# Merged stage of MLP and gated experts: similarities and gates run two tiles further ahead, with three rooms for finished gates

### What does this kernel compute?

```
q = (hidden_states @ Wq).reshape(b, t, 2, H, RET // 2)
sim = jnp.einsum('btphn,hkpn->pbthk', q, keys)
sc, ix = jax.lax.top_k(sim, KPH)
sx, sy = (sc[0], sc[1])
ixx, ixy = (ix[0], ix[1])
all_sc = (sx[..., :, None] + sy[..., None, :]).reshape(b, t, H, KPH * KPH)
all_ix = (ixx[..., :, None] * NKEYS + ixy[..., None, :]).reshape(b, t, H, KPH * KPH)
scores, pk = jax.lax.top_k(all_sc, KPH)
idx = jnp.take_along_axis(all_ix, pk, axis=-1)
de = down_embed[idx]
ue = up_embed[idx]
w = jnp.einsum('btd,bthkd->bthk', hidden_states, de)
w = jax.nn.silu(w) * jax.nn.softmax(scores, axis=-1)
experts_states = jnp.einsum('bthk,bthkd->btd', w, ue)
mlp = jax.nn.silu(hidden_states @ Wg + bg) * (hidden_states @ Wu + bu) @ Wd + bd
return mlp + experts_states
```

### What was edited?

The loop gets two more passes (LEAD = 2) and is counted by q. Similarities, lists of the best and picks are now of tile q; the MLP's hidden blocks are of tile i = q - 2, and projection, turning, output and `combine` of tile j = i - 4, as before relative to i. On VectorE the sums (tile q - 3) and the gates (tile g = q - 4) keep their distance to the similarities, so both are two tiles further ahead of the MLP and of the output; `weigh` stays with the output. Finished gates get three rooms: two new ones, and the query weights' room `wq_t`, which is read only at the stage's start. Within a pass, VectorE's second `gate` moves ahead of `total`, `shifts` moves behind the fourth `gate`, and ScalarE takes the small exponential (`exp_below`) between its third and fourth large one.

```diff
--- before.py
+++ after.py
@@ -818,6 +818,7 @@
     SIM = 2 * NH * NK
     XW = NH * NX
     LAG = TPC
+    LEAD = 2
     RING = 4
     KEPT = 8
     ORDER = (1, 0, 2, 3)
@@ -838,7 +839,8 @@
         logz = m.sb("logz", [P, 2 * NH])
         both = m.sb("both", [P, NH, FF])
         expd = m.sb("expd", [P, NH, FF])
-        gates = m.sb("gates", [P, FF])
+        own_gates = m.sb("gates", [P, LEAD, FF])
+        gates = [own_gates[:, n, :] for n in range(LEAD)] + [wq_t[:, :, :].rearrange("p g d -> p (g d)")]
         taken = m.sb("taken", [P, 1])
         heads = m.sb("heads_e", [P, 1])
         act_t = m.sb("act_t", [P, ET, P])
@@ -924,7 +926,7 @@
                 if j:
                     pe.wait_ge(weighted_ready, j)
                 for e in range(ET):
-                    mm = pe.transpose(pt[:, e, :], gates[:, e * P:(e + 1) * P], ident[:, :])
+                    mm = pe.transpose(pt[:, e, :], gates[j % len(gates)][:, e * P:(e + 1) * P], ident[:, :])
                 mm.then_inc(turned, 1)
 
             def output(j):
@@ -945,17 +947,19 @@
 
             pe.wait_ge(landed, 16 * LOADS)
             fold_keys()
-            for i in range(NT + LAG + 1):
+            for q in range(NT + LAG + LEAD + 1):
+                i = q - LEAD
                 j = i - LAG
-                if i < NT:
+                if 0 <= i < NT:
                     hidden(i, 0)
                 if j >= 1:
                     combine(j - 1)
                 if 0 <= j < NT:
                     project(j)
-                if i < NT:
+                if 0 <= i < NT:
                     hidden(i, 1)
-                    similar(i)
+                if q < NT:
+                    similar(q)
                 if 0 <= j < NT:
                     turn(j)
                     output(j)
@@ -970,9 +974,10 @@
                     act.wait_ge(h_ready, n)
                 act.activation(sg[:, :], pg[:, :], ACT.Silu, bias=bg[:, f:f + 1]).then_inc(sg_ready, 1)
 
-            def powers_of(k):
+            def powers_of(k, places):
                 act.wait_ge(shift_ready, k // 2 + 1)
-                for n, head in enumerate(ORDER):
+                for n in places:
+                    head = ORDER[n]
                     act.wait_ge(both_ready, k * NH + n + 1)
                     if k:
                         act.wait_ge(gate_ready, (k - 1) * NH + n + 1)
@@ -987,9 +992,11 @@
                          psim[:, 0:NH * NK].rearrange("p (h x) -> p h x", h=NH)[:, :, 0:NX])
                 act.copy(sim[:, i % RING, XW:], psim[:, NH * NK:]).then_inc(sim_kept, 1)
 
-            def logs(pair):
+            def exp_below(pair):
                 act.wait_ge(powers_ready, pair + 1)
                 act.activation(powers[:, :, :], powers[:, :, :], ACT.Exp).then_inc(exp_powers, 1)
+
+            def logs(pair):
                 act.wait_ge(z_ready, pair + 1)
                 act.activation(logz[:, :], z[:, :], ACT.Ln).then_inc(log_ready, 1)
 
@@ -997,23 +1004,29 @@
             act.wait_ge(fold_ready, 1)
             act.copy(wsim[:, :, :], fold[:, :, :]).then_inc(fold_kept, 1)
             act.activation(warm[:, :], bg[:, 0:1], ACT.Silu)
-            for i in range(NT + LAG):
-                j, k = i - LAG, i - LAG + 1
-                if i < NT:
+            for q in range(NT + LAG + LEAD):
+                i, k = q - LEAD, q - LAG + 1
+                j = i - LAG
+                if 0 <= i < NT:
                     hidden(i, 0)
                 if 0 <= j:
                     act.wait_ge(w_ready, j + 1)
                     if j:
                         act.wait_ge(weighted_ready, j)
                     act.activation(act_t[:, :, :], pw[:, :, :], ACT.Silu).then_inc(act_ready, 1)
-                if i < NT:
+                if 0 <= i < NT:
                     hidden(i, 1)
+                pair = q // 2 - 1 if q and q % 2 == 0 and q <= NT else None
                 if 0 <= k < NT:
-                    powers_of(k)
-                if i < NT:
-                    keep_similar(i)
-                if i and i % 2 == 0 and i <= NT:
-                    logs(i // 2 - 1)
+                    powers_of(k, range(NH - 1))
+                if pair is not None:
+                    exp_below(pair)
+                if 0 <= k < NT:
+                    powers_of(k, range(NH - 1, NH))
+                if q < NT:
+                    keep_similar(q)
+                if pair is not None:
+                    logs(pair)
 
         @block.vector
         def _(dve):
@@ -1094,14 +1107,14 @@
 
             def add_heads(j):
                 dve.wait_ge(add_ready, j * 3 + 2)
-                if j:
-                    dve.wait_ge(turned, j)
-                dve.scalar_tensor_tensor(gates[:, :], both[:, 0, :], 1.0, both[:, 2, :], ALU.mult, ALU.add,
+                if j >= len(gates):
+                    dve.wait_ge(turned, j - len(gates) + 1)
+                dve.scalar_tensor_tensor(gates[j % len(gates)], both[:, 0, :], 1.0, both[:, 2, :], ALU.mult, ALU.add,
                                          accum_out=taken[:, :]).then_inc(add_ready, 1)
 
             def add_rest(j):
                 dve.wait_ge(add_ready, j * 3 + 3)
-                last = gates[:, FF - 1:FF]
+                last = gates[j % len(gates)][:, FF - 1:FF]
                 dve.scalar_tensor_tensor(last, last, taken[:, :], heads[:, :], ALU.subtract, ALU.add).then_inc(gates_ready, 1)
 
             def weigh(j):
@@ -1119,49 +1132,51 @@
             dve.wait_ge(landed, 16 * LOADS)
             dve.memset(heads[:, :], float(NH)).then_inc(heads_set, 1)
             dve.wait_ge(heads_set, 1)
-            for i in range(NT + LAG + 1):
-                j, k = i - LAG, i - LAG + 1
-                gating, summing = 0 <= j < NT, 0 <= k < NT
-                odd = i % 2 == 1 and 3 <= i <= NT + 1
+            for q in range(NT + LAG + LEAD + 1):
+                i, g, k = q - LEAD, q - LAG, q - LAG + 1
+                j = i - LAG
+                gating, summing = 0 <= g < NT, 0 <= k < NT
+                odd = q % 2 == 1 and 3 <= q <= NT + 1
                 if gating:
-                    gate(j, 0)
+                    gate(g, 0)
+                    gate(g, 1)
                 if odd:
-                    total(i // 2 - 1)
-                if gating:
-                    gate(j, 1)
-                if odd:
-                    shifts(i // 2 - 1)
-                if i < NT:
+                    total(q // 2 - 1)
+                if 0 <= i < NT:
                     hidden(i, 0)
                 if gating:
-                    add_gates(j, 0, 1)
-                    gate(j, 2)
+                    add_gates(g, 0, 1)
+                    gate(g, 2)
                 if summing:
                     if k:
                         dve.wait_ge(add_ready, 3 * k - 2)
                     dve.wait_ge(sim_kept, k + 1)
                     pair_sums(k, 1)
-                if j >= 1:
+                if 1 <= j <= NT:
                     add(j - 1)
                 if gating:
-                    gate(j, 3)
-                    add_gates(j, 2, 3)
-                    add_heads(j)
-                    add_rest(j)
+                    gate(g, 3)
+                if odd:
+                    shifts(q // 2 - 1)
+                if gating:
+                    add_gates(g, 2, 3)
+                    add_heads(g)
+                    add_rest(g)
                 if summing:
                     pair_sums(k, 0)
                     pair_sums(k, 2)
                     pair_sums(k, 3)
-                if i < NT:
+                if 0 <= i < NT:
                     hidden(i, 1)
-                    lists(i)
-                if 1 <= i <= NT:
-                    pick(i - 1)
-                if i < NT:
-                    pairs(i)
-                if i and i % 2 == 0 and i <= NT:
-                    below_best(i // 2 - 1)
-                if gating:
+                if q < NT:
+                    lists(q)
+                if 1 <= q <= NT:
+                    pick(q - 1)
+                if q < NT:
+                    pairs(q)
+                if q and q % 2 == 0 and q <= NT:
+                    below_best(q // 2 - 1)
+                if 0 <= j < NT:
                     weigh(j)
```

### Where does the old version spend its time?

One profiled execution on the slowest core, in us unless ns is written; L12 is line 12 of the kernel. 1 busy time (PEld: TensorE's weight loads), 2 busy tenths in 40 slices (PEclk: granted clock), 3 DMA queues, 4 the chain that ended last, 5 costly groups with the idle time before them and its releaser, 6 DMA issues. The chain is left out here.

```text
span 2569.7 us, 50804 instructions
## 1 busy us (share of the span) xinstructions
PE 2360.7 (92%) x21394; PEld 1435.0 (56%) x21394; DVE 1807.3 (70%) x2926; ACT 1359.0 (53%) x2241; POOL 333.4 (13%) x191
## 2 busy tenths in 40 slices
PE   6999999999999897899999999879978888888887
PEld 3532222222222374577777777756544878878775
DVE  1878888888886184698999989935977254454555
ACT  3467777777777564455445544542323153434343
POOL 4300000000000014000000000002023433242420
PEclk9999999999999998999999999989989799999998
DMA  6533242232400111000000000010013222223220
GB/s 183 146 56 41 26 51 25 35 42 26 50 1 1 32 50 33 0 1 1 1 1 1 1 1 1 1 39 0 1 71 131 63 80 75 79 93 92 94 85 19
DMA packets 84953, 111.03 MB, mean 43 GB/s; under 512 B 19059, under 2 KB 67830, under 8 KB 82166
## 3 DMA queue, kind: packets, MB, share of 16 engines
q1 hardware_dynamic: 84726, 107.79, 17.7%
HBM read 82.19 MB, written 25.17 MB: 42 GB/s over the span
## 5 line engine op out<-in xcount | busy, mean ns | idle before, releaser
L418 DVE TENSOR_REDUCE top<-scores 128x1 f32<-128x1024 f32 x512 | 602.7, 1218 | 120.8 <-PE scores L254 120.7
L401 ACT ACTIVATE XT<-front 128x512 f32<-128x512 f32 x1024 | 552.8, 600 | 155.5 <-PE front L265 142.9
L254 PE MATMUL scores<-ks,qs 96*128 96x512 bf16 x1024 | 342.8, 382 | 17.7 <-DMA ks<-k_parts 12.8
L265 PE MATMUL front<-qs,ks 99*128 99x512 bf16 x1024 | 348.1, 384 | 10.6 <-DMA qs<-top_rows 6.0
L265 PEld LDWEIGHTS front<-qs,ks 99*128 99x128 bf16 x1024 | 97.8, 97 | 326.6 <-ACT XT L401 237.7
L254 PEld LDWEIGHTS scores<-ks,qs 96*128 96x128 bf16 x1024 | 100.3, 98 | 113.2 <-DMA ks<-k_parts 13.2
L1088 DVE SCALAR_TENSOR_TENSOR both<-both,picks,expd 128x1024 f32<-128x1024 f32 x128 | 162.1, 1277 | 0.0
L1008 ACT ACTIVATE act_t<-pw_e 128x1024 f32<-128x1024 f32 x32 | 32.8, 1026 | 234.6 <-PE pw_e L918 234.6
L1081 DVE TENSOR_TENSOR both<-sim 128x1024 f32<-128x1024 f32 x128 | 150.6, 1219 | 0.0
L2018 POOL TENSOR_SCALAR xb<-hot_d,own_k 128x1024 f32<-128x1024 f32 x32 | 121.4, 3795 | 153.0 <-DMA hot_d<-kept_xt 151.5
L979 ACT ACTIVATE expd<-both,shift 128x1024 f32<-128x1024 f32 x128 | 137.8, 1139 | 3.5 <-DVE both L1081 3.1
(11 more groups left out here) (314 smaller groups left out, 3999.3 us busy)
## 6 DMA issues: line engine op xcount, KB each, us to landing
qs<-q_parts SPq DMA_DIRECT2D x96, 128.0 KB, 5.7
ks<-k_parts SPq DMA_DIRECT2D x96, 128.0 KB, 6.2
expert_slot<-in_b_up SPq DMA_DIRECT2D x4, 2048.0 KB, 8.8
expert_slot<-in_a_up SPq DMA_DIRECT2D x4, 2048.0 KB, 10.5
hot_d<-kept_xt SPq DMA_DIRECT2D x128, 64.0 KB, 2.1
expert_slot<-in_route_down SPq DMA_DIRECT2D x4, 2048.0 KB, 12.0
q_parts<-spare SPq DMA_DIRECT2D x16, 384.0 KB, 3.0
k_parts<-spare SPq DMA_DIRECT2D x16, 384.0 KB, 3.1
```

The source lines that it names most:

```text
L254: mm = pe.matmul(scores[:, slot, half * CH:(half + 1) * CH], qs[0:STACK, u % SLOTS, h, q * P:(q + 1) * P], ks[0:STACK, u % SLOTS, h, half ...
L265: pe.matmul(scores_t[:, n % BANKS, :], ks[0:ROWS, u % SLOTS, h, kb * P:(kb + 1) * P], qs[0:ROWS, u % SLOTS, h, qh * CH:(qh + 1) * CH], sta ...
L401: act.activation(probs[:, t % DEPTH, h, :], scores_t[:, n % BANKS, :], ACT.Exp, scale=float(HD) ** -0.5).then_inc(probs_ready, 1)
L418: dve.tensor_reduce(top[:, n % TOPS:n % TOPS + 1], scores[:, slot, :], AX.X, ALU.max).then_inc(job_read, 1)
```

### What were the times without the change?

| what | value |
|---|---|
| median of 3 runs | 2572.57 us (2563.98 to 2573.71) |
| profiled execution: time, span | 2571.63 us, 2569.7 us |
| PE (TensorE matmul) busy | 2360.7 us (92%) |
| DVE (VectorE) busy | 1807.3 us (70%) |
| ACT (ScalarE) busy | 1359.0 us (53%) |
| POOL (GpSimd) busy | 333.4 us (13%) |
| mean granted TensorE clock | 0.965 |

### What was predicted before the run?

The prediction took TensorE to bound the steady part; 11 to 12 us back in the drain and 11 us more in the fill sum to near zero, giving 2572 us, 8 times in 10 between 2562 and 2583.

### What happened to the run time?

The kernel now needs 0.55% more time.

The changed kernel took 2585.61 us (median; 2582.66 to 2587.83) against 2572.45 us of the kernel before in the same comparison: 13.2 us more, a ratio of 1.0055 with a 95% interval of 1.0037 to 1.0073. The prediction had no change, 2572 us, with 2583 us as the top of its range.

The account below looks back on a forecast made before the run.

Parts of the forecast that it names:

- The steady part: Middle of the stage: TensorE bounds it, busy 200.00 of 200 us, and a pass of 19.94 us stays what it was.
- The drain: Stage's end: 8 us back from waits and lower clock, 3.5 us from two passes losing similarities, 11 to 12 in all.
- The fill: Stage's start: lone similarities and four passes, 6.5 + 9 + 13 + 17 + 17 = 62 to 63 us, 11 more than before.
- that bubble: In the fill, the wait at the first logarithms, 4.28 us, said to stay.
- slower case: Lower clock in first full passes (+5 us), steady passes 0.4 us longer on 26 tiles (+10 us): 2588 us; slower 0.09.

### Why was the prediction wrong?

The prediction was no change, 2572 us within 2562 to 2583; the kernel took 2585.61 us, 13.2 us more than before (ratio 1.0055, 1.0037 to 1.0073). It named the mechanism, gating work of VectorE moved from the end of the stage, where TensorE waits for it, to its start, where TensorE waits for it too, and mis-sized one of the two: it put the loss at the start at 11 us, and 22.4 were measured.

**The main cause.** The change lets VectorE's gates and the similarities run two tiles ahead of TensorE's outputs. This lead puts the gating work of tiles 0 and 1 into two passes at the start of the stage in which TensorE has only hidden blocks and a similarity to compute, and it puts two lone similarities ahead of the first hidden block. The way from the stage's first matmul to its first projection grew from 55.17 to 77.56 us (+22.39), and the rest of the stage shrank from 613.95 to 603.19 (-10.76): +11.63 us, out of the 13.2. Of the 22.39, 7.07 are the later start of the first hidden block behind the lone similarities, 13.42 the four longer passes up to the first full one, and 1.90 the lower clock at the start of that one. With the gates of just those two tiles almost left out, the changed kernel's ratio to the kernel before fell from 1.0055 to 1.0010 (0.9998 to 1.0022), and the two passes fell from 17.95 and 19.61 us to 13.23 and 15.60, which is 8.73 of the 13.42; the 1.90 shrank to 0.10. The same cut in the kernel before changed nothing (1.0000, 0.9985 to 1.0014). With leads of 0, 1, 2 and 3 tiles the first hidden block came after 3.54, 8.49, 10.62 and 16.22 us and the first projection after 55.04, 65.36, 77.56 and 93.16 us.

**The steady part: right.** The prediction said that TensorE bounds it and that a pass stays as it is. It took 19.94 us before and after, with TensorE busy 200 of 200 us.

**The drain: right in size, with half of its reason.** The prediction had 11 to 12 us back at the stage's end; the part from the first projection to the end gave 10.76. Of this, 7.6 us are the last four passes, 14.83, 13.14, 11.36 and 11.35 us long where they were 14.97, 16.48, 13.30 and 13.53, and 2.7 us the two passes ahead of them, which lost similarities; the forecast had 8 and 3.5. The forecast put the 8 down to waits and to the lower clock. It was the waits alone: in the last four passes TensorE was idle for 9.8 us before and 3.2 after, and its granted clock was 0.97 in both. With a lead of one tile 7.25 us of it were there already, so the second tile of lead adds 3.5 us of gain, against 12.2 us more up to the first projection.

**The fill: this step failed.** For the start of the stage, up to where TensorE has a full pass, the prediction summed 62 to 63 us and compared with 51.60 us, for a loss of about 11. The measured loss was 22.4. Three things were missing:

- 3.4 us, the comparison itself. The 62 to 63 us ended where the first full pass begins; the 51.60 us ended at the first projection, which comes 3.43 us into that pass. Like for like, it was 48.2 us.
- 6.2 us, passes estimated too short. The terms were 6.5 for the lone similarities and 9, 13, 17 and 17 for four passes; the trace after has 7.1 (the first hidden block 10.62 us behind the stage's first matmul in place of 3.55) and 9.7, 14.4, 17.9 and 19.6. The largest miss is the last, where VectorE, on top of its work, waits 2.80 us for the MLP's activation, which stands on ScalarE behind the second pair's logarithms and table loads. The prediction had counted that bubble once, for the first pair.
- 1.9 us, the clock. The first full pass began behind a wait of 6.09 us and its first hidden block's product ran at 1.2 GHz (granted clock 0.50): the way from its start to the projection took 5.33 us in place of 3.43. The prediction's slower case held a loss of this kind, at 5 us ("drop TensorE's clock into the first full ones"), its sum did not. The Trainium skill ("Trainium Architecture — The Big Picture", "What this means for kernel authors") says that TensorE runs at 1.2 or 2.4 GHz by its recent activity. By that rule, the trace agrees: 3.57 us lay between two product starts behind the wait and 1.72 in the run of work after it.

With the 10.9 us that the prediction had (62.5 - 51.6), these make 10.9 + 3.4 + 6.2 + 1.9 = 22.4 us.

**The slower case: its time was near, one half of its reason was not.** It had 2588 us from a clock loss and from a steady pass made 0.4 us longer by VectorE's new order. The clock loss at the first full pass was 1.9 us where it had 5, and the steady pass lost nothing, so that the time was near is luck. The order was also tried by itself: without a lead it gave a ratio of 1.0004 (0.9988 to 1.0020), and the lead with the old order gave 1.0049 (1.0033 to 1.0066), as slow as the whole change.

What stays open: how much of the fill's loss is the second limit, ScalarE's chain through the logarithms. With the gates of the first two tiles almost left out, the second of the two passes still took 15.60 us, with a wait of 4.78 us for ScalarE in it. Another order on ScalarE in these two passes was not tried, nor was a kernel without the lone similarities. The parts of the stage come from one profile of each kernel, in which differences of 2 to 4 us at its start are chance, as the last section shows.

### What carries over to other kernels?

Running one engine's work further ahead in a pipeline, as here, adds passes at the start in which that engine has its whole work and the bounding one only a part of its own. Before doing it, write out per pass of fill and drain what each engine has to do and take the larger of the two, from the same mark to the same mark; here the drain gained 10.8 us and the fill lost 22.4. With leads of one, two and three tiles, the gain of each further tile fell off (7.3, then 3.5 us; the third was not measured cleanly) while its cost did not (10.2, 12.2, then 15.6 us). Count the rooms (the buffers for finished gates) with the lead: with three rooms for a lead of three tiles a pass went from 19.94 to 24.17 us.

### What did the runs show of the hardware?

One 128x256 addition on VectorE with two SBUF inputs took 0.41 us in most places and 4.34 us once, in the profile of before, while GpSimd made its 16 additions. VectorE, then GpSimd, before:

```profile
1024.00 4.34 DVE L1043 TENSOR_TENSOR sums<-best 128x256 f32<-128x256 f32 x1
```

```profile
1008.44 19.62 POOL L878 TENSOR_TENSOR X<-X,bd 128x512 f32<-128x512 f32 x16 [2.70 <-POOLq L50]
```

GpSimd ended at 1028.06 us and the addition at 1028.34. Without a lead and with the new order it took 4.81 us and ended 0.28 us after GpSimd's last addition too; in the kernel before with the gates of the first two tiles almost left out the same addition, at the same place, took 0.42 us in the middle of GpSimd's work. The Trainium skill ("SBUF — State Buffer", "SBUF: two separate sides") tells of a port pair that VectorE and GpSimd share, which the first to start holds for the whole instruction. The trace agrees in that VectorE's addition ended only behind GpSimd's last, and differs in the length: one of GpSimd's additions took 1.26 us, and VectorE's stood through several in a row. The blocking is read from these times and was not tested by itself. It puts some 2 us of chance into the stage's fill: the first projection came after 55.17 us with the long addition and after 52.86 in that variant of the kernel before, without it. The profile of the changed kernel had no long one there, 0.69 us at most, so the loss of 22.4 us in its fill is, if anything, 2 us too small.

The clock at the stage's start is another source of chance. The first lone similarity took 1.98 us in the profile of the changed kernel and 3.78 us in the four others with a lead; with a lead of two tiles the first hidden block came 1.8 and 3.5 us later for it.
